# Four-layer gated cross-attention block: the output projection of two attentions four tiles behind, GpSimd's order and guess of the inverse root, and the first attention's scores on four quarters

### What is the reference?

```python
# layer norm
(x - mean) / sqrt(var + 1e-05)
# first attention: 16 heads of 64, from x (64, 64, 128) to the context (64, 64, 128)
softmax(q k^T / 8) v Wu + bu              # Wq, Wk, Wv: 128 x 1024, Wu: 1024 x 128
# second attention: 16 heads of 8, with biases
softmax(q k^T / sqrt(8)) v Wo + bo
# fourth attention: 16 heads of 8, a bias per head and distance on the scores,
# and one more zero score in the denominator (total + 1)
```

### What was edited?

In the second and fourth attention the output projection and the residual update run four tiles behind the scores instead of three, with two buffers for the heads; the layer normalisation of a group comes one step later, and its guess of the inverse root moves from VectorE (three instructions) to GpSimd (two). GpSimd's step becomes: scale tile u-2, expand the keys of u+1, bias, Newton. In the first attention the scores of the two sequences go to the two halves of the PSUM partitions, so that the four matmuls of a pair of heads name four different quarters of the array; the values, their bias, the centring and the sum of heads follow the new placement. The diff, cut to its core:

```diff
--- before.py
+++ after.py
...
@@ -204,7 +204,8 @@
         vm_all = cut(5 * HP * 32)
         vm = [vm_all[:, k * HP * 32:(k + 1) * HP * 32] for k in range(5)]
         ex = [cut(1024) for _ in range(3)]
-        pt, ht, bvb = cut(1024), cut(256), cut(P)
+        pt, bvb = cut(1024), cut(P)
+        ht = [cut(256) for _ in range(2)]
         prod = [cut(1024) for _ in range(2)]
         wo_sb = arena[:, 10188:10700]
 
...
@@ -279,7 +280,16 @@
             i.then_inc(sem["ln_aggr_done"], 1)
             dve.wait_ge(sem["ln_aggr_done"], n + 1)
 
-            var = moments_sb[:, 0:2 * w].rearrange("p (w c) -> p w c", c=2)[:, :, 1]
+            if not guess:
+                return
+            guess_dve(dve, n, w)
+
+        def variances(w):
+            return moments_sb[:, 0:2 * w].rearrange("p (w c) -> p w c", c=2)[:, :, 1]
+
+        def guess_dve(dve, n, w):
+
+            var = variances(w)
             dve.tensor_scalar(newt_sb[:, 0:w], var, EPS, -0.5, ALU.add, ALU.mult).then_inc(sem["ln_shifted"], 1)
             dve.wait_ge(sem["ln_shifted"], 2 * n + 1)
             dve.tensor_scalar(shift_sb[:, 0:w], newt_sb[:, 0:w].bitcast(I32), 1, None,
...
@@ -287,6 +297,16 @@
             dve.wait_ge(sem["ln_shifted"], 2 * n + 2)
             dve.tensor_scalar(rstd_sb[:, 0:w].bitcast(I32), shift_sb[:, 0:w], -1.0, float(0x5F3759DF + 0x40000000 - 0x00400000),
                               ALU.mult, ALU.add).then_inc(sem["ln_guessed"], 1)
+
+        def guess_pool(pool, n, w):
+
+            pool.wait_ge(sem["ln_aggr_done"], n + 1)
+            pool.tensor_scalar(newt_sb[:, 0:w], variances(w), EPS, -0.5, ALU.add, ALU.mult).then_inc(sem["ln_shifted"], 2)
+            pool.wait_ge(sem["ln_shifted"], 2 * n + 2)
+            pool.tensor_scalar(rstd_sb[:, 0:w].bitcast(I32), newt_sb[:, 0:w].bitcast(I32), -0.5,
+                               float(0x5F3759DF - 0x40000000 - 0x00400000), ALU.mult, ALU.add).then_inc(
+                sem["ln_guessed"], 1)
+            pool.wait_ge(sem["ln_guessed"], n + 1)
 
         def ln_pool(pool, n, t, w, keep=None):
             newton_pool(pool, n, w)
...
@@ -442,9 +462,10 @@
             def value(t, p):
 
                 pe.wait_ge(sem["q_ready"], t + 1)
-                for j in range(2):
-                    i = pe.matmul(Q0[:, j * 512:(j + 1) * 512], c0[p], a0_w("v")[:, j * 512:(j + 1) * 512],
-                                  start=True, stop=True)
+                for b in range(2):
+                    for h2, h in enumerate(halves()):
+                        i = pe.matmul(Q0[h, b * 512:(b + 1) * 512], c0[p][:, b * S:(b + 1) * S],
+                                      a0_w("v")[:, h2 * 512:(h2 + 1) * 512], start=True, stop=True)
                 i.then_inc(sem["v_projected"], 1)
 
             def step(u, p):
...
@@ -461,10 +482,11 @@
                         pe.wait_ge(sem["scores_centred"], u)
                     pe.sem_inc(sem["pe_passed"], 1)
                     for c in range(8):
-                        for b in range(2):
+                        for b, rb in enumerate(halves()):
                             at = slice(c * P + b * 64, c * P + b * 64 + 64)
-                            for h in halves():
-                                i = pe.matmul(S0[h, at], qt0[p][h, at], kt0[p][h, at], start=True, stop=True)
+                            for h2, h in enumerate(halves()):
+                                i = pe.matmul(S0[rb, h2 * 512 + c * 64:h2 * 512 + c * 64 + 64], qt0[p][h, at],
+                                              kt0[p][h, at], start=True, stop=True)
                     i.then_inc(sem["scores_ready"], 1)
                 if on(u, -1):
                     query(u + 1)
...
@@ -499,12 +521,11 @@
                         pe.wait_ge(sem["heads_ready"], t)
                     pe.sem_inc(sem["pe_passed"], 1)
                     for b in range(2):
-                        r = slice(64 * b, 64 * b + 64)
                         for c in range(8):
-                            for h2 in range(2):
-                                i = pe.matmul(K0[64 * h2:64 * h2 + 64, b * 512 + c * 64:b * 512 + c * 64 + 64],
-                                              v0[1 - p][r, c * P + h2 * 64:c * P + h2 * 64 + 64],
-                                              pt0[r, c * P + h2 * 64:c * P + h2 * 64 + 64], start=True, stop=True)
+                            for h in halves():
+                                i = pe.matmul(K0[h, b * 512 + c * 64:b * 512 + c * 64 + 64],
+                                              v0[1 - p][h, b * 512 + c * 64:b * 512 + c * 64 + 64],
+                                              pt0[h, c * P + b * 64:c * P + b * 64 + 64], start=True, stop=True)
                     i.then_inc(sem["heads_summed"], 1)
                 if on(u, 2):
                     if not on(u, 1):
...
@@ -526,7 +547,10 @@
                 evict(K0, kt0[p], col("bk0").unsqueeze(2).broadcast_to([P, 8, P]), "k_ready", "k_projected", t)
 
             def evict_v(t, p):
-                evict(Q0, v0[p], row("bv0").rearrange("p (c t) -> p c t", c=8), "v_ready", "v_projected", t)
+                dve.wait_ge(sem["v_projected"], t + 1)
+                dve.tensor_tensor(v0[p].rearrange("p (b x) -> p b x", b=2), Q0.rearrange("p (b x) -> p b x", b=2),
+                                  view(slab1, WA0, "bv").unsqueeze(1).broadcast_to([P, 2, 512]), ALU.add).then_inc(
+                    sem["v_ready"], 1)
 
             def step(u, p):
                 t = u - 1
...
@@ -548,9 +572,10 @@
                     dve.wait_ge(sem["scores_ready"], u + 1)
                     dve.tensor_reduce(rs_sb[:, 0:H], s, AX.X, ALU.max).then_inc(sem["row_max_ready"], 1)
                     dve.wait_ge(sem["row_max_ready"], u + 1)
-                    dve.tensor_tensor(e0[p].rearrange("p (h t) -> p h t", h=H), s,
-                                      rs_sb[:, 0:H].unsqueeze(2).broadcast_to([P, H, S]),
-                                      ALU.subtract).then_inc(sem["scores_centred"], 1)
+                    dve.tensor_tensor(e0[p].rearrange("p (c i t) -> p i c t", c=8, i=2),
+                                      S0.rearrange("p (i c t) -> p i c t", i=2, c=8),
+                                      rs_sb[:, 0:H].rearrange("p (i c) -> p i c", i=2).unsqueeze(3).broadcast_to(
+                                          [P, 2, 8, S]), ALU.subtract).then_inc(sem["scores_centred"], 1)
                 if on(u, -1):
                     evict_q(u + 1, 1 - p)
                 if on(u, 2):
...
@@ -667,14 +692,14 @@
 
             def output(pe, t):
                 pe.wait_ge(sem["heads_ready"], n("heads_ready", t + 1))
-                pe.wait_ge(sem["scores_centred"], n("scores_centred", min(t + 3, NT)))
+                pe.wait_ge(sem["scores_centred"], n("scores_centred", min(t + 4, NT)))
                 if t:
                     pe.wait_ge(sem["x_updated"], updates_attn(L, t - 1))
                 pe.sem_inc(sem["pe_passed"], 1)
                 for plane in range(2):
                     for b, r in enumerate(halves()):
                         k = 2 * plane + b
-                        i = pe.matmul(OUT13[r, :], ht[:, plane * P + b * S:plane * P + (b + 1) * S],
+                        i = pe.matmul(OUT13[r, :], ht[t % 2][:, plane * P + b * S:plane * P + (b + 1) * S],
                                       wo_sb[:, k * D:(k + 1) * D], start=plane == 0, stop=plane == 1)
                 i.then_inc(sem["out_projected"], 1)
 
...
@@ -695,8 +720,8 @@
                 pe.wait_ge(sem["probs_ready"], n("probs_ready", t + 1))
                 if t:
                     pe.wait_ge(sem["probs_t_ready"], n("probs_t_ready", t))
-                if u > 8:
-                    pe.wait_ge(sem["xt_tile_ready"], L * NT + ((u - 9) // GT + 1) * GT)
+                if u > 9:
+                    pe.wait_ge(sem["xt_tile_ready"], L * NT + ((u - 10) // GT + 1) * GT)
                 pe.sem_inc(sem["pe_passed"], 1)
                 for c in range(HP):
                     i = pe.transpose(PTB[:, c * P:(c + 1) * P], ex[t % 3][:, c * P:(c + 1) * P], ident)
...
@@ -716,7 +741,7 @@
 
             def turn_rows(pe, g):
                 pe.wait_ge(sem["xn_ready"], ln_number_attn(L, g) + 1)
-                pe.wait_ge(sem["probs_t_ready"], n("probs_t_ready", min(4 * g + 7, NT)))
+                pe.wait_ge(sem["probs_t_ready"], n("probs_t_ready", min(4 * g + 8, NT)))
                 if g:
                     pe.wait_ge(sem["xt_tile_ready"], L * NT + g * GT)
                 pe.sem_inc(sem["pe_passed"], 1)
...
@@ -733,9 +758,9 @@
                     pe.matmul(HT[:, 0:D], bvb, w_attn(1, "o"), start=True, stop=True).then_inc(sem["bias_ready"], 1)
                 project(pe, 0)
                 project(pe, 1)
-                for u in range(NT + 5):
-                    if 0 <= u - 3 < NT:
-                        output(pe, u - 3)
+                for u in range(NT + 6):
+                    if 0 <= u - 4 < NT:
```

(60 more changed lines are left out.)

### Where does the old version spend its time?

The page is one execution under the profiler, slowest core; times in us unless marked ns, Lnnn a source line. Parts: engine busy times, 40 slices in busy tenths (PEclk is TensorE's granted clock), DMA queues, the critical chain, the costliest instruction groups (busy, mean ns, idle before and its releaser), DMA issues.

```text
span 2687.1 us, 46229 instructions
## 1 busy us (share of the span) xinstructions
PE 1844.7 (69%) x16354; PEld 1254.6 (47%) x16354; DVE 1350.1 (50%) x3060; ACT 820.3 (31%) x1362; POOL 979.5 (36%) x1540
## 2 busy tenths in 40 slices
PE   3999997904605666568944899967888566564292
PEld 3888887203504444236822334423555344342292
DVE  6766665020255555243486455545666566762011
ACT  1222222401203444211212777731222234331041
POOL 0444444054363444150240355540111455550524
PEclk9999999956856777589966999977999677765596
DMA  4000000013470000032533677720000000000263
GB/s 172 1 0 0 0 0 1 0 69 94 125 45 10 1 1 1 0 114 61 186 124 104 245 285 286 291 91 23 0 0 0 0 1 1 1 1 0 92 205 103
DMA packets 87638, 183.89 MB, mean 68 GB/s; under 512 B 24144, under 2 KB 68304, under 8 KB 82640
## 3 DMA queue, kind: packets, MB, share of 16 engines
q1 hardware_dynamic: 69952, 127.42, 13.1%
q0 software_dynamic: 17408, 53.84, 7.9%
q10 hardware_dynamic: 144, 0.86, 0.1%
HBM read 157.44 MB, written 24.64 MB: 68 GB/s over the span
## 4 chain that ended last, share of the span: by engine, by line
PE 38%; DVE 19%; issue 18%; POOL 13%; ACT 7%; DMA 4%; POOLq 1%; SPq 0%; DVEq 0%; ACTq 0%
PE ps L1743 4%; PE ps L1710 3%; PE ps L1723 2%; PE ps L428 2%; PE ps L467 2%; POOL slots_x L1920 2%; PE ps L474 2%; DVE rs_sb L853 2%; DMA arena<-fac_d 2%; POOL slab L1936 2%; ACT slab L1214 2%; PE ps L1445 2%; DVE stats_sb L273 2%; PE ps L1129 1%; PE ps L690 1%
## 5 line engine op out<-in xcount | busy, mean ns | idle before, releaser
L372 PE MATMUL ps<-const_sb,xns_sb 128*128 128x128 f32 x192 | 47.7, 367 | 215.3 <-POOLq L1958 175.9
L1214 ACT ACTIVATE slab<-slab,const_sb 128x2560 f32<-128x2560 f32 x64 | 155.2, 2427 | 44.4 <-DMA arena<-fac_d 44.4
L1129 PE MATMUL ps<-slab,arena 128*32 128x320 f32 x2048 | 161.2, 459 | 4.3 <-ACT slab L1214 4.2
L918 POOL TENSOR_TENSOR arena<-arena,const_sb 128x512 f32<-128x512 f32 x64 | 67.0, 1047 | 248.2 <-ACT arena L766 125.4
L1909 POOL DMA_INDIRECT slab<-in_experts,wrow_sb x48 | 47.0, 979 | 287.8 <-PE ps L1743 118.8
L1789 ACT ACTIVATE arena<-ps,slab 128x256 f32<-128x256 f32 x160 | 67.0, 470 | 272.4 <-PE ps L1710 271.0
L2086 ACT ACTIVATE arena<-ps 128x512 f32<-128x512 f32 (+1 forms) x104 | 62.1, 597 | 277.8 <-PE ps L2023 277.8
L782 ACT ACTIVATE arena<-ps 128x1024 f32<-128x1024 f32 x64 | 65.5, 1023 | 261.0 <-PE ps L702 261.0
L2033 PEld LDWEIGHTS ps<-slab,arena 128*128 128x128 f32 (+1 forms) x832 | 105.1, 192 | 79.6 <-DVE arena L2123 45.7
L677 PE MATMUL ps<-arena 128*64 128x128 f32 x512 | 59.8, 370 | 114.2 <-ACT arena L794 114.2
L1700 PE MATMUL ps<-const_sb,arena 128*128 128x128 f32 x128 | 25.4, 283 | 163.3 <-DMA arena<-slots_x 102.0
(11 more groups left out here) (269 smaller groups left out, 4743.1 us busy)
## 6 DMA issues: line engine op xcount, KB each, us to landing
slab<-pos_d SPq DMA_DIRECT2D x32, 2560.0 KB
slab<-in_experts POOLq DMA_DIRECT2D x16, 578.0 KB, 4.3
arena<-slots_x SPq DMA_DIRECT2D x64, 128.0 KB, 4.3
slots_y<-slab SPq DMA_DIRECT2D x64, 128.0 KB, 2.5
slots_x<-zeros_sb SPq DMA_DIRECT2D x1, 3072.0 KB, 27.3
slab<-in_wa SPq DMA_DIRECT2D x1, 2048.0 KB, 14.2
ctx_sb<-in_ctx_t SPq DMA_DIRECT2D x1, 2048.0 KB, 19.0
xn_sb<-in_mask SPq DMA_DIRECT2D x1, 2048.0 KB, 11.4
```

Of the source, the lines that this page charges most:

```text
L372: i = pe.transpose(out_ps[:, u * P:(u + 1) * P], xns_sb[:, u * D:(u + 1) * D], ident)
L918: pool.tensor_tensor(kexp[t % 2].rearrange("p (b h t) -> p b h t", b=2, h=4), kt[t % 2].rearrange("p (b t) -> p b t", b=2).unsqueeze(2).br ...
L1129: i = pe.matmul(GATHERED[2 * kind + s][32 * a:32 * a + 32, :], kvw[u % 2][:, at:at + 32], hat[u % 3][:, h * NK * S:(h + 1) * NK * S], star ...
L1214: act.activation(h, h, ACT.Abs, scale=PLACE_SCALE, bias=const("minus_key")).then_inc(sem["distances_ready"], 1)
```

### How long did it take before?

| what | before |
|---|---|
| time of the kernel | 2692.01 us |
| the profiled execution, its time and its span | 2689.11 us, 2687.1 us |
| TensorE matmul, busy | 1844.7 us (69%) |
| VectorE, ScalarE, GpSimd, busy | 1350.1, 820.3, 979.5 us |
| mean granted clock of TensorE | 0.818 |
| first attention, 50 to 455 us: PE, DVE, POOL busy; clock | 392.48, 271.62, 168.37 us; 1.00 |
| second attention, 815 to 1100 us: PE, DVE, ACT, POOL busy; clock | 186.00, 159.24, 124.11, 126.24 us; 0.75 |
| of it four tiles, 950 to 984.5 us | 22.01, 20.50, 15.68, 16.43 us; 0.80 |
| fourth attention, 2110 to 2440 us: PE, DVE, ACT, POOL busy; clock | 200.33, 207.42, 120.56, 173.82 us; 0.69 |
| starts of the probability transposes (L702) of five tiles of the second attention | 950.46, 960.30, 968.37, 976.20, 984.49 us |
| starts of the scores (L467) of three tiles of the first attention | 150.79, 163.57, 176.06 us |
| starts of the residual update (L841) of four tiles of the fourth attention | 2277.05, 2285.15, 2295.92, 2304.95 us |

### What was predicted before the run?

It took a two-step loop to bind the second and fourth attention, and TensorE, then VectorE's chain, the first. 2692 - 48 - 40 + 6 (fill and drain) - 11 gave about 2599 us; predicted 2600, range 2560 to 2652 us.

### Faster or slower?

Faster: a run takes 3.6% less time than it did.

The kernel takes 2596.9 us after the change (median of four runs, 2590.47 to 2599.5) against 2692.9 us for the kernel before beside it: a ratio of 0.964, 95% interval 0.9621 to 0.9659. The profiled execution after has a span of 2588.5 us at a mean granted clock of 0.834.

What follows compares the result with a forecast made beforehand.

Steps and rivals of the forecast that it cites:

- That step of the prediction: Second and fourth attention: with the output four tiles behind, scores follow the centring directly; TensorE idled 2.41 us for the copy.
- a loop over two steps: Second and fourth attention: reciprocal through centring binds next, 11.5 to 13 us, about 6.2 us a tile instead of 7.8 to 8.3.
- an extra of 3 us: Group step, second and fourth attention: GpSimd's Newton steps, now with the guess, delay a scale by some 3 us.
- the 45 counted: Second attention: eight groups at about 28 instead of 34.0 us gain 48 us, less 3 for fill and drain.
- the 37 counted: Fourth attention: eight groups gain 40 us, less 3 for fill and drain.
- VectorE's guess of the inverse root: Fourth attention, group step: VectorE loses the guess that ended last, 1.45 and 1.84 us.
- its 5 us a group: Fourth attention: a group of four tiles takes 5 us less, VectorE having one more pass per tile there.
- 1.15 us for the scores: First attention: four array quarters instead of two cut the scores from 2.08 to about 1.15 us.
- 0.2 us lost on the sum of heads: First attention: the heads may lose 0.2 us.
- VectorE's chain taking over: First attention: VectorE's chain from value eviction to normalised rows takes over, limiting the gain to 0.35 us a tile.
- 11 us in sum: First attention: total gain of 11 us, counted at 0.35 us a tile.
- The strongest way to a slower end: GpSimd's loop keeps ordinary steps at 8 us, 16 group steps grow 2 us, first attention's heads 6; 2730 us, slower 0.05.

### Why the prediction held in the sum, and where its steps missed

**The main cause.** The output projection four tiles behind instead of three, the lag, is the largest single part of the gain, and GpSimd's new order, the scale ahead of the keys' expansion, comes next. With the lag undone alone the kernel rose by about 49 us, with GpSimd's old order back alone by about 41. Without the first attention's part some 84 us were gained: the lag alone gave about 47 of them, and the new order with the guess of the inverse root on GpSimd, without the lag, about 34. In the second attention neither does much by itself (9.5 and 10.5 us, and 31.6 us together). What the lag removes is TensorE's wait, in program order, for ScalarE's copy of the heads ahead of output and scores: 114.2 us in both attentions before, none after, 111.5 us with the lag undone. That step of the prediction was right.

**Why 114 us of wait gave 47 to 49 us.** The prediction named a loop over two steps, through the reciprocal, GpSimd's scale, the transposes and the heads, as the one to bind next, at 6.2 us a tile. With GpSimd's old order back alone it binds in ordinary steps: in the step read there the scale started 3.3 us after its reciprocal was ready, behind the eviction and the expansion of keys, TensorE waited 2.72 us for it, and the step took 6.95 us. The prediction gave the order no share. With the new order, in the group read, the one step that the normalisation does not reach takes 5.35 us, with no wait for the scale. What is left of that wait stands in the group: 3.63 us behind the Newton steps, and 2.30 us in the step behind the row transposes. Over both attentions it grew from 36.6 to 102.3 us.

The prediction also had no term for TensorE's clock. Between the kernel with the lag undone and the changed one the two attentions differ by 53.3 us in one profile each. Of these TensorE's idle time makes only 14.7 us; the other 38.6 us are its busy time, for the same matmuls, at a granted clock of 0.79 and 0.75 instead of 0.75 and 0.68. How much of that lay on the chain that ended last is not shown.

**The mis-sized term: the group step.** The prediction gave a group of four tiles of the second attention about 28 us, with an extra of 3 us for the step that holds the layer normalisation. Measured: 30.75 us, 9.4 us above four steps of 5.35. So the second attention gained 31.6 us and not the 45 counted. The prediction saw the scale delayed by the Newton steps, and overlooked that TensorE also waits, 2.56 us in the group step read, for the normalised rows, with the next output and scores behind them. That wait stood in the trace of the kernel before already, where ScalarE copied the heads (L794) only behind the normalisation, so that taking away the wait for the copy left this one in place:

```profile
957.38 0.86 PE L724 MATMUL ps<-const_sb,xn_sb 128*128 128x128 f32 x4 [2.50 <-ACTq L805]
957.41 0.38 ACT L794 ACTIVATE arena<-ps 128x256 f32<-128x256 f32 x1 [0.22 <-ACT xn_sb L801]
```

Over both attentions it was 59.0 us before and 47.4 after. With the row transposes put one step later, and nothing else, a group took 26.13 us and the kernel fell by a further 48 us.

**The fourth attention** was undersized: 47.7 us against the 37 counted. The prediction named VectorE's guess of the inverse root there, 1.45 and 1.84 us in each of eight groups, 26 us in all, and did not split its 5 us a group. With the guess back on VectorE alone this attention lost 8.5 us, and the kernel 12: with the guess on GpSimd that engine's row of work, expansion, bias, guess and Newton steps, ends last in the group step. So the guess gave less than its own length, and the lag, with order and guess as before, gave 36.5 us here in one profile, about what was counted for everything.

**The first attention** went as counted: 1.15 us for the scores (measured 1.16), 0.2 us lost on the sum of heads (2.08 against 1.91), VectorE's chain taking over (in every second step), 11 us in sum (measured 13.0). Of the 0.92 us that the scores saved and the 0.17 us that the heads cost, 0.75 net, 0.42 us a tile reached the end. No run undoes this part alone. The Trainium skill, page "TensorEngine Tiling (Array Packing)", section "Tiling Modes", says that four 64 x 64 tiles load weights and multiply independently of each other. The trace agrees: with four quarters named instead of two the same 32 matmuls took 1.16 us instead of 2.08, a factor of 1.8.

**The sum** of 2600 us lies 3 us from the measured time by luck: two misses offset each other, 13 us too much for the second attention and 11 too little for the fourth. The strongest way to a slower end, 2730 us, needed ordinary steps that stay at 8 us; with the new order the step that the normalisation does not reach takes 5.35 us.

### What carries over to other kernels?

When a wait on a pipeline's loop is taken away, write down the next loop, over two steps if need be, and look at each engine's program order along it: an engine that takes its work in order delays the urgent instruction behind one that could wait. Count the periodic step (here every fourth) by itself, engine by engine, as the ordinary step says nothing of it. Moving a rare piece of work one more step behind its producer can give as much as moving the regular one: here the row transposes gave 48 us, the output projection 49. And read TensorE's busy time beside its waits: with fewer waits the same matmuls took 38 us less here in the two attentions.

### What did the runs show of the hardware that was not expected?

Two VectorE instructions on four elements per partition took 0.79 and 1.82 us in the second attention before, while a third one right behind them took 0.17 us. The timeline of the kernel before shows them beside GpSimd:

```profile
973.15 1.05 POOL L918 TENSOR_TENSOR arena<-arena,const_sb 128x512 f32<-128x512 f32 x1 [4.50 <-ACT arena L766]
...
973.43 0.79 DVE L283 TENSOR_SCALAR newt_sb<-moments_sb 128x4 f32<-128x4 f32 x1
...
974.15 1.90 POOL L926 TENSOR_TENSOR arena<-arena,rs_sb 128x1024 f32<-128x1024 f32 x1
974.25 1.82 DVE L285 TENSOR_SCALAR shift_sb<-newt_sb 128x4 int32<-128x4 int32 x1
...
976.11 0.17 DVE L288 TENSOR_SCALAR rstd_sb<-shift_sb 128x4 int32<-128x4 int32 x1
```

Each of the two ends 0.02 us after the GpSimd instruction that ran beside it (973.43 + 0.79 = 974.22 against 974.20; 976.07 against 976.05), so its time follows GpSimd's instruction and not its own work. The Trainium skill, page "SBUF — State Buffer", section "Who interferes with whom", says that VectorE and GpSimd share a pair of ports as an exclusive lock, held for a whole instruction, and that a tensor_scalar can need it. The trace agrees, with 1.82 us beside GpSimd's scale and 0.17 us for the third instruction, with nothing on GpSimd beside it. On GpSimd itself the guess takes 0.20 us an instruction.
